# Values ahead of the expert's part in the round behind each gate product

## What was changed

In the rounds 16, 32, 48 and 61 of a block TensorE does the values ahead of the part (rounds 16, 32, 48) or ahead of the first quarter of the projection (round 61); before, they stood behind it. On VectorE the gated sum of a finished group stands at the head of its round, ahead of VectorE's share of the part; before, it stood behind it.

```diff
 GATE_ROUNDS = (ST - 1, 2 * ST - 1, 3 * ST - 1, LAST_PART)
+VALUES_FIRST = tuple(k + 1 for k in GATE_ROUNDS)
...
@@ TensorE, rounds @@
-                    for j, u, part in parts[:1]:
+                    early = 0 if k in VALUES_FIRST else 1
+                    for j, u, part in parts[:early]:
                         readers = unit_part(j, u, part, readers)
-                    if PROJECT_ROUND <= k < PROJECT_ROUND + NG - 1:
+                    if PROJECT_ROUND < k < PROJECT_ROUND + NG - 1:
                         project_first(i, k - PROJECT_ROUND, readers)
                     if k > 0:
                         values(i, k - 1)
                     elif i > 0:
                         values(i - 1, ROUNDS - 1)
+                    if k == PROJECT_ROUND:
+                        project_first(i, 0, readers)
                     if (i, LAG, 1) in parts:
                         readers = shared_out(i, readers)
-                    for j, u, part in parts[1:]:
+                    for j, u, part in parts[early:]:
                         readers = unit_part(j, u, part, readers)
@@ VectorE, rounds @@
                 for k in range(ROUNDS):
+                    if k % ST == 0 and k > 0:
+                        collapse(i, k // ST - 1)
+                    elif k == 0 and i > 0:
+                        collapse(i - 1, NG - 1)
                     if experts:
...
-                    if k % ST == 0 and k > 0:
-                        collapse(i, k // ST - 1)
-                    elif k == 0 and i > 0:
-                        collapse(i - 1, NG - 1)
                     if k in GATE_ROUNDS:
                         gates(i, GATE_ROUNDS.index(k))
```

## The program it belongs to

```python
align = jnp.einsum('bhtd,bhsd->bhts', q, k)
resonance = jax.nn.sigmoid((align - THRESH) * SHARP)
gate_q = jnp.einsum('bhtd,d->bht', q, gq)
gate_k = jnp.einsum('bhsd,d->bhs', k, gk)
modulation = resonance * gate_q[..., :, None] * gate_k[..., None, :]
collapse = jnp.einsum('bhts,bhsd->bhtd', modulation, v)
return collapse @ Wo + bo
...
for e in range(E):
    out = out + comb[:, e:e + 1] * _swiglu(xn, gate_up_w[e], down_w[e])
out = out + _swiglu(xn, shared_gate_up_w, shared_down_w)
```

## Baseline

| | us |
|---|---|
| median of 3 runs | 707.93 |
| lowest, highest | 705.41, 708.19 |
| the profiled execution, its own time | 705.83 |
| its span in the profile | 703.6 |
| TensorE busy (matmul) | 610.5 (87%) |
| ScalarE busy | 566.1 (80%) |
| VectorE busy | 408.3 (58%) |
| TensorE's share of the chain that ended last | 72% |

### One profiled run, no edit

One profiled execution on the slowest core, in us unless ns is written; L12 is line 12 of the kernel. 1 busy time (PEld: TensorE's weight loads), 2 busy tenths in 40 slices (PEclk: granted clock), 3 DMA queues, 4 the chain that ended last, 5 costly groups with the idle time before them and its releaser, 6 DMA issues.

```text
span 703.6 us, 15281 instructions
## 1 busy us (share of the span) xinstructions
PE 610.5 (87%) x5928; PEld 256.3 (36%) x5928; DVE 408.3 (58%) x1105; ACT 566.1 (80%) x664; POOL 138.8 (20%) x131
## 2 busy tenths in 40 slices
PE   3587999999999999999999999999999999256960
PEld 2453211112322344442333444423334444156850
DVE  6875284940452454537744656477446564785996
ACT  1578899999899999989989999899899998023630
POOL 1123000000013212200324322003243220030413
PEclk9889999999999999999999999999999999767995
DMA  8600001540015344430353445303544443047922
GB/s 321 251 31 31 31 9 20 232 150 1 8 53 177 116 121 133 142 98 11 99 151 134 135 131 143 112 11 99 143 135 122 136 135 116 0 152 254 391 74 56
DMA packets 47638, 82.02 MB, mean 117 GB/s; under 512 B 5456, under 2 KB 25168, under 8 KB 47568
## 3 DMA queue, kind: packets, MB, share of 16 engines
q1 hardware_dynamic: 45088, 76.31, 33.4%
q0 software_dynamic: 2048, 4.20, 2.1%
q10 hardware_dynamic: 432, 0.54, 0.3%
HBM read 64.59 MB, written 16.45 MB: 115 GB/s over the span
## 4 chain that ended last, share of the span: by engine, by line
PE 72%; DVE 10%; issue 6%; ACT 4%; POOL 3%; DMA 2%; SPq 0%; POOLq 0%; DVEq 0%
PE AV L889 37%; PE GB L963 14%; PE S L875 7%; PE UO L875 3%; PE GB L910 2%; ACT res L759 2%; DVE gate_q L1566 1%; DVE coll L1273 1%; POOL y_tok L654 1%; PE GB L958 1%; PE UO L855 1%; POOL xs_dram L640 1%; POOL res L654 1%; PE GB L835 1%; PE GB L899 1%
## 5 line engine op out<-in xcount | busy, mean ns | idle before, releaser
L759 ACT ACTIVATE res<-S 128x1024 f32<-128x1024 f32 x348 | 349.5, 1067 | 23.1 <-PE S L875 11.2
L889 PE MATMUL AV<-res,vg 128*8 128x512 f32 x2048 | 304.2, 595 | 1.8 <-DVE coll L1273 1.8
L759 ACT ACTIVATE res<-UO 128x1024 f32<-128x1024 f32 x164 | 175.4, 1070 | 8.3 <-PE S L875 6.7
L666 POOL TENSOR_TENSOR work<-work 128x512 f32<-128x512 f32 x46 | 58.4, 1270 | 266.2 <-DVE work L1407 265.9
L875 PE MATMUL S<-qT,kT 32*128 32x512 f16 x696 | 104.0, 387 | 2.7 <-ACT res L759 2.2
L1390 DVE TENSOR_SCALAR work<-GB,scl 128x512 f32<-128x512 f32 x55 | 44.5, 809 | 63.2 <-PE GB L963 62.3
L963 PE MATMUL GB<-xT,gu_ring 128*128 128x128 f16 x1044 | 74.0, 221 | 6.0 <-DVE gate_q L1566 2.3
L875 PEld LDWEIGHTS S<-qT,kT 32*128 32x128 f16 x696 | 25.8, 91 | 144.0 <-ACT res L759 91.8
L733 ACT ACTIVATE work<-work,scl 128x512 f32<-128x512 f32 x64 | 46.8, 732 | 28.7 <-DVE work L1390 28.7
L640 POOL DMA_INDIRECT xs_dram<-xrow,slot x32 | 32.3, 1008 | 188.7 <-issue 145.6
L963 PEld LDWEIGHTS GB<-xT,gu_ring 128*128 128x128 f16 x1044 | 59.1, 98 | 25.8 <-issue 17.4
(11 more groups left out here) (258 smaller groups left out, 688.0 us busy)
## 6 DMA issues: line engine op xcount, KB each, us to landing
gu_ring<-gu_dram SPq DMA_DIRECT2D x48, 512.0 KB, 3.4
dn_ring<-dn_dram SPq DMA_DIRECT2D x52, 256.0 KB, 2.9
work<-in_gu SPq DMA_DIRECT2D x8, 512.0 KB, 10.6
gu_dram<-gu_ring SPq DMA_DIRECT2D x8, 512.0 KB, 2.7
kT<-gu_dram SPq DMA_DIRECT2D x8, 512.0 KB, 5.2
ys_dram<-work SPq DMA_DIRECT2D x45, 64.0 KB, 2.7
work<-in_down SPq DMA_DIRECT2D x8, 256.0 KB, 11.0
dn_dram<-dn_ring SPq DMA_DIRECT2D x8, 256.0 KB, 2.9
```

The lines of the kernel that those rows point to most:

```text
L666: nc.gpsimd.tensor_tensor(hid[u % 2], prod[u % 2], sg[u % 2], ALU.mult).then_inc(hid_ready, 1)
L759: nc.scalar.activation(res[:, k % 2, 2 * half:2 * half + 2, :].rearrange("p h t -> p (h t)"), score_banks(i, k, half).rearrange("p h t -> ...
L889: mm = nc.tensor.matmul(AV[32 * j:32 * j + HD, :], vg[:, s, G * g + j, :], res[:, k % 2, j, :], start=s == 0, stop=s == ST - 1)
```

## Forecast, written ahead of the run

TensorE was taken to set the pace where the change acts, ScalarE only a little behind. Gate parts 1.5, rounds 48 2.0 and projections 1.6 summed to 5.1 us off, taken as 4.3 for block 0: 703.6 us, range 701.4 to 706.4.

## On the chip

The kernel needs nearly the same time, 0.47% less.

The kernel takes 703.24 us, median of 8 runs (702.87 to 705.08), against 706.73 us for the kernel before in 8 runs (705.41 to 708.19). The ratio is 0.9953, with a 95% interval from 0.9940 to 0.9965: 3.3 us faster by the ratio, 3.5 us between the two medians. The profiled execution took 703.23 us; its span is 701.0 us, against 703.6 before.

A forecast was written before the change was run, and what follows sets the result against it.

The forecast's parts named there:

- something for block 0: Block 0 up to its projection: paced by ScalarE, so 4.3 us was taken instead of the summed 5.1 us.
- Faster by over 0.5%: Outcome class for the whole kernel's time: more than 0.5% faster than before; chance 0.55.
- within 0.5%: Outcome class for the whole kernel's time: no more than 0.5% from before; chance 0.41.
- The gate_q waits leave TensorE's path: First product into GB behind a gate product: values cover VectorE's copy of the gate rows, removing 12 waits, 5.5 us.
- The values no longer wait for the gated sum: Next round's values: the gated sum starts right behind its values, not behind VectorE's part; 1.8 us in 7 places.
- ceiling of 7.3 us: Most the change could gain on TensorE: 5.5 us of gate-copy waits and 1.8 us of gated-sum waits.
- A projection start is worth 0.4 us: Each of the four projections: 0.4 us off, 1.6 us in all.
- A round 48 is worth 0.66 us: Each of the three rounds 48: 0.46 plus 0.2 us off, 2.0 us in all.
- A gate part is worth 0.3 us: Five places in rounds 16 and 32 whose part is a gate: 0.3 us off each, 1.5 us in all.
- The way to a slower kernel that it named: Every gate part: later clip and SiLU open a ScalarE gap of 0.8 us or more, parts miss GB readers; about 709 us.
- the forecast's ScalarE mechanism: Gate parts: clip's delay makes SiLU and sigmoids 0.3 us later, spending ScalarE's 0.84 us lead; scores wait 0.1 to 0.2 us.

## Review

### Why the prediction was right on the time, and where its steps missed

**Main cause.** The kernel is 3.3 us faster (703.24 against 706.73 us, ratio 0.9953) because TensorE, which sets the pace where the change acts, no longer stands still while VectorE copies the gate rows out of the PSUM bank GB: 12 waits of 0.46 us, each worth 0.53 us of a round. At the four starts of the output projection all of it is gained (2.1 us), and at the three rounds 48, whose part is a down product, 0.44 us each (1.3 us). At the five places whose part is a gate product (rounds 16 and 32) nothing was gained: a new wait stands there, and they are 0.12 us longer each (0.6 us). Together −2.8 us, which is what the traces have between the same scores.

**The time.** 703.6 us was forecast, within 701.4 to 706.4, and 703.24 measured. That it came so close is partly luck. The forecast took 4.3 us off the 707.93 us of the first three runs; eight runs put the kernel before at 706.73, 3.5 us above the kernel after, so a starting point 1.2 us too high made up for a gain counted 0.8 us too large. Within the gain, too, the errors ran both ways: 1.5 us off was counted for the gate parts, and 0.6 us came on; 2.0 us was counted for the rounds 48, and 1.3 came; 1.6 us was counted for the projections, less something for block 0, and 2.1 came. "Faster by over 0.5%" was given 0.55 and "within 0.5%" 0.41; by the ratio it is 0.47% faster, the less likely of the two.

**The gate_q waits leave TensorE's path.** Right: all 12 are gone, and the values, in their new place, waited for no sigmoid. The Trainium skill, page "Trainium Architecture — The Big Picture", section "Inside one NeuronCore", says that the engines run in parallel and synchronize only through semaphores. The trace agrees: in the kernel after, VectorE copies `gate_q` from 385.45 to 386.14 us while TensorE's values run from 385.67 us on; in the kernel before, TensorE stood still 0.46 us at the product that needed GB.

**The values no longer wait for the gated sum, 1.8 us in 7 places.** Three of the seven, 0.7 us; these are the ones behind round 48. The other four waits, 0.29 us each, are as they were. They stand in rounds without an expert part, where the sum started 0.07 us behind its values in either order; behind round 48 it started 0.59 us behind them before, and 0.07 us after. The forecast's sum had counted only the three; its ceiling of 7.3 us had all seven.

**A projection start is worth 0.4 us.** Too small: 0.53 us, in all four blocks. The forecast took something off for block 0, believing it paced by ScalarE up to there; it gave the same 0.53 us. In block 0 ScalarE does run its sigmoids back to back up to round 60, and the rounds take 1.83 us, but those with a quarter of the projection take 2.39 us, as in the other blocks, and there ScalarE stands idle between its sigmoids.

**A round 48 is worth 0.66 us.** The mechanism was right and a term was missing. The gate copy gave 0.53 us and the gated sum 0.30 us (a wait of 0.22), but the up product of round 49 now waits 0.32 us for the copy of the down product, which costs 0.39, so that 0.44 us is left. With TensorE's new order alone, and the gated sum left behind VectorE's part, the kernel took 706.9 us (ratio 1.0005): the values behind round 48 then wait 0.82 us for the sum, and the stretch is 0.44 us longer than before. So behind round 48 the two halves of the change are worth something only together; at the projections TensorE's half alone gave the full 0.53 us. The sum's new place alone, with TensorE's order as before, took 714.09 us in its one run and 8.55 us more in the rounds, as VectorE then waits for values that come later.

**A gate part is worth 0.3 us.** This is the step that missed, in sign. The forecast looked for the cost on ScalarE: clip and SiLU 0.3 us later, sigmoids later, ScalarE's lead ahead of the values spent, scores waiting 0.1 to 0.2 us for a bank. (The clip is VectorE's reading of the gate product out of GB, and SiLU is ScalarE's step behind it.) SiLU was indeed later, by 0.45 us counted from the scores of round 32, and idle 0.66 us instead of 0.21. But the lead was not spent. It was 0.77 us before (the forecast read 0.84, with the sigmoids' end at 390.67; the row gives 389.73 + 1.01 = 390.74) and is 0.43 us after (391.36 − 390.93). What TensorE met was GB itself: the down product of the next round waits 0.58 us for the clip of 0.81 us, as only 0.33 us of scores stand between it and the gate product. Before, 0.97 us of values stood there too. The forecast asked what covers the reader ahead of the part, and not what had covered the reader behind it. The way to a slower kernel that it named had parts that miss their GB readers in it, which is this; but it tied them to a growing gap of ScalarE, and the wait is there without one.

The runs show it in both directions. With the new order in rounds 48 and 61 alone (703.7 us), the five clip waits go, the five `gate_q` waits return, and the rounds are 0.57 us shorter than with the full change. With values first one round longer, in 17 and 33 too (702.55 us), the clip waits go as well, and TensorE meets the next in line: 0.45 us in three places and 0.56 us in two for the bank of a sigmoid behind the late SiLU, with 0.8 us gained in all. Only there did the forecast's ScalarE mechanism come to bear, and it was larger than 0.1 to 0.2 us. The device times of these two kernels can't be told from the 703.24 us of the full change; the differences are those of the rounds in one trace of each.

That GB may not be written while its reader is at work is the kernel's own wait. The Trainium skill, page "PSUM — Partial Sum Buffer", section "PSUM bank collisions raise a hardware error", has the rule to guard PSUM by semaphores per bank and quadrant, because the hardware does not stall by itself. No run here shows a collision. What the runs of the full change show is the price of the guard where the work between two users of the bank is shorter than its reader: waits of 0.32 and 0.58 us.

**Left open.** The ratio gives 3.3 us and the rounds 2.8; whether the 0.5 us between them is real can't be told, as the interval reaches from 2.5 to 4.2 us and the profiled executions differ, where nothing was changed, by up to 2.1 us in the time ahead of round 1 of block 0 and by 1.1 us in the time behind the last scores (107.1 to 108.2 us).

### What to carry to other kernels

Work that is moved ahead of a wait is taken from somewhere, and there it may have covered another wait: where all products of a chain go through one bank, list every pair of neighbours with the reader between them and what covers it, for the old order and the new. Moving 0.97 us of values paid where the neighbour behind had a short reader or none (0.44 and 0.53 us), and lost where it had one of 0.81 us.

When the order on one engine is turned, look at the order of the engine that reads it: here TensorE's half alone took 706.9 us, no gain, and VectorE's half alone cost 8.55 us of rounds. And where a program repeats itself, subtract the start of the same instruction in two traces: it settled terms of 0.1 us that device times with a spread of 2 us could not. Price a wait by the change of the round, and not by the idle time shown: here each wait between two groups of products was worth 0.07 us more.

### What the runs showed that was not expected

- Runs of one kernel spread over about 2 us (702.87 to 705.08 us after the change), but a stretch of rounds whose code is the same agrees to 0.02 us from block to block and from trace to trace, except for rounds 2 to 5 of block 0, which move by up to 0.2 us and make it up among themselves. The profiled executions start round 1 of block 0 between 49.03 and 51.18 us, with nothing changed ahead of it.
- In block 0, paced by ScalarE at 1.83 us a round until the gate rows of round 60, the removed wait of round 61 counted in full (0.53 us).
